# Second attention: a PSUM bank moved from exponent scores to maximum scores, with banks turning by a running count; SyncE issues the maxima first in both attention layers

### Which function is being tuned?

```python
# first attention (16 heads of 16; q, k with rotary embedding)
scores = jnp.einsum('bhqd,bhkd->bhqk', q, k) * scale
scores = jnp.where(causal, scores, jnp.finfo(jnp.float32).min)
ex = jnp.exp(scores - jnp.max(scores, axis=-1, keepdims=True))
attn = ex / (jnp.sum(ex, axis=-1, keepdims=True) + 1e-08)
o = jnp.einsum('bhqk,bhkd->bhqd', attn, v)
...
# second attention (16 query heads, one k and v for all)
scores = jnp.einsum('bhqd,bkd->bhqk', q, k) * scale
probs = jax.nn.softmax(scores, axis=-1)
out = jnp.einsum('bhqk,bkd->bhqd', probs, v)
return out @ Wo + bo
...
x = _layernorm(x + attention(x))
```

### What does the change do?

In the second attention two banks hold exp scores and three hold max scores, as in the first. The bank of a max part is now its running number in the batch modulo the number of banks, where it was its number in the head. So the wait for all earlier readers at a batch's first part, which exp scores had, is now with max scores. In both attentions SyncE's loads of a group's stacks, which stood at heads 4, 7, 11 and 15, move to heads 5, 9, 13 and 1 of the next batch, each behind the maxima of that head; the waits for the q and k stores move from head 4 to the first of these loads.

```diff
--- before.py
+++ after.py
@@ -178,7 +178,7 @@
 
 
 
-    E_BANKS, M_BANKS = (2, 3) if causal else (3, 2)
+    E_BANKS, M_BANKS = 2, 3
     row_parts = [(0, 0), (0, P), (1, 0), (2, 0)] if causal else [(qb, 0) for qb in range(TB)]
     NM = row_parts[-1][0] + 1
     last_of_part = [qb == TB - 1 or row_parts[qb + 1][0] != row_parts[qb][0] for qb in range(TB)]
@@ -195,8 +195,8 @@
     def e_bank(head, part):
         return (head * NE + part) % E_BANKS
 
-    def m_bank(part):
-        return part % M_BANKS
+    def m_bank(head, part):
+        return (head * NM + part) % M_BANKS
 
     with ExitStack() as ctx:
         def sb(n, shape, dt=F32):
@@ -327,10 +327,10 @@
                                 n = (bm * H + hm) * NM + part
                                 if col == 0:
 
-                                    at(pe, m_reduced, n - M_BANKS + 1)
+                                    at(pe, m_reduced, n if hm == 0 and part == 0 and not causal else n - M_BANKS + 1)
                                 w = (qb + 1) * P if causal else S
                                 kr = ks[0:MAX_ROW, hm, 0:w] if causal else ks[0:MAX_ROW, par if bm is b else 1 - par, :]
-                                mm = pe.matmul(m_ps[:, m_bank(part), col:col + w], qs[0:MAX_ROW, hm, qb * P:(qb + 1) * P],
+                                mm = pe.matmul(m_ps[:, m_bank(hm, part), col:col + w], qs[0:MAX_ROW, hm, qb * P:(qb + 1) * P],
                                                kr, start=True, stop=True)
                                 if last_of_part[qb]:
                                     mm.then_inc(m_scored, 1)
@@ -347,7 +347,7 @@
                             n = (b * H + s) * NE + bk
                             if bk not in done[:i]:
 
-                                at(pe, e_exped, n if s == 0 and bk == 0 and not causal else n - E_BANKS + 1)
+                                at(pe, e_exped, n - E_BANKS + 1)
                             kr = ks[:, s if causal else par, kb * P:(kb + 1) * P]
                             w = (S - q0) if causal else S
                             mm = pe.matmul(e_ps[:, e_bank(s, bk), col:col + w], kr, qs[:, s, q0:S], start=True, stop=True)
@@ -655,7 +655,7 @@
                                     dve.wait_ge(m_scored, n + 1)
                                 w = (qb + 1) * P if causal else S
                                 col = mx[:, hm * TB + qb:hm * TB + qb + 1]
-                                scores = m_ps[:, m_bank(part), first:first + w]
+                                scores = m_ps[:, m_bank(hm, part), first:first + w]
                                 if causal:
                                     ins = dve.tensor_tensor_reduce(junk[:, S * part + first:S * part + first + w], scores,
                                                                    mask[:, S - w:S], 1.0, MASKED, ALU.add, ALU.max, col)
@@ -775,24 +775,26 @@
                             if causal:
                                 sp.dma_start(k_dram[bass.ds(b + 1, 1)].rearrange("o r (e i) h t -> (o i h) (r e) t", e=2),
                                              k_parts.rearrange("p r e t -> p (r e) t").bitcast(F32)).then_inc(k_written, DMA)
-                                sp.wait_ge(k_written, (b + 2) * DMA)
                             else:
 
                                 at(sp, e_scored, b * H * NE)
                                 for n, r in enumerate((0, 1, 0)):
                                     sp.dma_start(ks[n * HD:(n + 1) * HD, 1 - par, :].bitcast(F32),
                                                  k_parts[:, r, :].bitcast(F32)).then_inc(ks_landed, DMA)
-                            sp.wait_ge(q_written, (b + 2) * DMA)
-                        if s in (4, 7, 11, 15) and exists(b + 1):
-
-                            gt = (4, 7, 11, 15).index(s)
-                            at(sp, e_scored, (b * H + gt * GH + GH) * NE)
-                            hs = slice(gt * GH, (gt + 1) * GH)
-                            for n, (rq, rk) in enumerate(((0, 0), (0, 1), (1, 0))):
-                                for dram, stack, r in ((q_dram, qs, rq), (k_dram, ks, rk))[:2 if causal else 1]:
-                                    sp.dma_start(stack[n * HD:(n + 1) * HD, hs, :].bitcast(F32),
-                                                 dram[bass.ds(b + 1, 1), r, :, hs, :].rearrange("o d h t -> (o d) h t")
-                                                 ).then_inc(stack_landed[gt], DMA)
+                        if s % GH == MAX_AT:
+                            bt, gt = (b + 1, g - 1) if g else (b, GROUPS - 1)
+                            if exists(bt):
+                                if gt == 0:
+                                    sp.wait_ge(q_written, (bt + 1) * DMA)
+                                    if causal:
+                                        sp.wait_ge(k_written, (bt + 1) * DMA)
+                                at(sp, e_scored, ((bt - 1) * H + gt * GH + GH) * NE)
+                                hs = slice(gt * GH, (gt + 1) * GH)
+                                for n, (rq, rk) in enumerate(((0, 0), (0, 1), (1, 0))):
+                                    for dram, stack, r in ((q_dram, qs, rq), (k_dram, ks, rk))[:2 if causal else 1]:
+                                        sp.dma_start(stack[n * HD:(n + 1) * HD, hs, :].bitcast(F32),
+                                                     dram[bass.ds(bt, 1), r, :, hs, :].rearrange("o d h t -> (o d) h t")
+                                                     ).then_inc(stack_landed[gt], DMA)
                         if s == 5 and exists(b - 1):
                             at(sp, y_evac, (b - 1) * 2)
                             sp.dma_start(xr[:], rows(x_in, b - 1)).then_inc(xr_landed, DMA)
```

### What did one profiled run look like?

How to read it: one execution, slowest core, us unless ns; L and a number is a source line. 1 busy time by engine, 2 the same in 40 slices (tenths; PEclk the granted TensorE clock), 3 DMA queues, 4 the chain that set the end, 5 groups by cost and what they waited for, 6 DMA issues and landing times. The chain is left out here.

```text
span 3713.5 us, 68083 instructions
## 1 busy us (share of the span) xinstructions
PE 2963.6 (80%) x18456; PEld 2134.6 (57%) x18456; DVE 2288.4 (62%) x6534; ACT 1813.0 (49%) x3390; POOL 1550.7 (42%) x1687
## 2 busy tenths in 40 slices
PE   5888888888876566299999418999999999996575
PEld 3656555565655455199999404555555555555575
DVE  4677777777754344344444456877777777774466
ACT  2555455555543222166666434665665666662154
POOL 5454545454426666388788530011110110113556
PEclk8999999999887777599999758999999999996588
DMA  4655465646524545488888873222232232213432
GB/s 101 112 112 110 92 126 98 125 90 127 91 74 161 176 165 173 128 141 144 142 142 145 200 243 67 69 64 53 62 76 53 58 79 53 58 48 115 152 105 86
DMA packets 297202, 410.13 MB, mean 110 GB/s; under 512 B 37534, under 2 KB 243871, under 8 KB 287648
## 3 DMA queue, kind: packets, MB, share of 16 engines
q1 hardware_dynamic: 238880, 317.43, 35.3%
q0 software_dynamic: 57984, 88.91, 11.9%
HBM read 214.31 MB, written 189.27 MB: 109 GB/s over the span
## 5 line engine op out<-in xcount | busy, mean ns | idle before, releaser
L479 ACT ACTIVATE l_probs<-l_ps_exp 128x512 f32<-128x512 f32 (+1 forms) x1792 | 959.6, 568 | 745.8 <-PE l_ps_exp L353 728.5
L333 PE MATMUL l_ps_max<-l_k_stack,l_q_stack 126*128 126x512 f32 (+3 forms) x2048 | 762.5, 408 | 108.0 <-DVE l_row_max L660 72.5
L663 DVE TENSOR_REDUCE l_row_max<-l_ps_max 128x1 f32<-128x512 f32 x1024 | 683.1, 687 | 247.4 <-PE l_ps_max L333 214.2
L353 PE MATMUL l_ps_exp<-l_q_stack,l_k_stack 128*128 128x512 f32 (+3 forms) x2048 | 710.9, 390 | 56.9 <-DMA l_q_stack<-l_max_parts 41.8
L333 PEld LDWEIGHTS l_ps_max<-l_k_stack,l_q_stack 126*128 126x128 f32 x2048 | 386.5, 199 | 455.2 <-DVE l_row_max L663 261.0
L660 DVE CUSTOM_DVE_ANT_0 l_junk<-l_ps_max,l_causal_mask 128x128 bf16<-128x128 f32 (+3 forms) x1024 | 459.4, 483 | 251.4 <-PE l_ps_max L333 237.0
L353 PEld LDWEIGHTS l_ps_exp<-l_q_stack,l_k_stack 128*128 128x128 f32 x2048 | 405.0, 198 | 266.4 <-ACT l_probs L479 101.5
L377 PE MATMUL l_ps_o<-l_probs,l_v_ones 128*32 128x512 f32 (+3 forms) x4096 | 496.1, 558 | 15.6 <-ACT l_o_raw L471 12.1
L697 POOL TENSOR_SCALAR_AFFINE_SELECT l_probs<-l_probs 128x384 f32<-128x384 f32 (+1 forms) x512 | 204.4, 422 | 408.0 <-ACT l_probs L479 407.6
L724 POOL TENSOR_TENSOR l_x_residual<-l_x_residual,l_b_out 128x1024 f32<-128x1024 f32 x32 | 76.4, 2387 | 678.8 <-DMA l_x_residual<-x 678.8
L1734 POOL DMA_INDIRECT e_sorted_rows<-e_x_rows,e_positions x256 | 266.8, 1042 | 168.2 <-issue 143.2
(11 more groups left out here) (306 smaller groups left out, 6647.1 us busy)
## 6 DMA issues: line engine op xcount, KB each, us to landing
l_q_stack<-l_q_stacked SPq DMA_DIRECT2D x384, 128.0 KB, 3.9
e_x_tile<-e_sorted_rows SPq DMA_DIRECT2D x272, 138.0 KB
l_q_stacked<-l_q_parts SPq DMA_DIRECT2D x32, 1024.0 KB, 5.3
l_k_stack<-l_k_stacked SPq DMA_DIRECT2D x192, 128.0 KB, 6.0
l_x_to_turn<-x SPq DMA_DIRECT2D x32, 512.0 KB, 5.1
l_k_stacked<-l_k_parts SPq DMA_DIRECT2D x16, 1024.0 KB, 4.5
l_x_residual<-x SPq DMA_DIRECT2D x32, 512.0 KB, 4.5
x<-l_y_out SPq DMA_DIRECT2D x32, 512.0 KB, 4.7
```

Of the source, the lines that this page charges most:

```text
L333: mm = pe.matmul(m_ps[:, m_bank(part), col:col + w], qs[0:MAX_ROW, hm, qb * P:(qb + 1) * P], kr, start=True, stop=True)
L353: mm = pe.matmul(e_ps[:, e_bank(s, bk), col:col + w], kr, qs[:, s, q0:S], start=True, stop=True)
L479: act.activation(probs[:, g % 2, j, c * S:c * S + width[c]], e_ps[:, e_bank(s, c), 0:width[c]], ACT.Exp, scale=SCALE).then_inc(e_exped, 1)
L663: ins = dve.tensor_reduce(col, scores, AX.X, ALU.max)
```

### How fast was the old version?

| what | value |
|---|---|
| median time of 3 runs | 3711.09 us |
| the profiled execution: its own time, its span | 3715.23 us, 3713.5 us |
| granted TensorE clock, mean | 0.882 of full speed |
| TensorE matmul busy | 2963.6 us (80%) |
| VectorE busy | 2288.4 us (62%) |
| ScalarE busy | 1813.0 us (49%) |
| GpSimd busy | 1550.7 us (42%) |
| row-max reductions, second attention (L663), 1024 of them | mean 687 ns |
| exponentials, both attentions (L479), 1792 of them | mean 568 ns |

### What did the forecast say?

The prediction took TensorE, issuing in order, to set the pace in both attentions. It summed 3711 + 75 (second attention) - 10 (first attention) = 3776, say 3770 us, range 3705 to 3820.

### What happened to the run time?

New time over old: 1.0781, so slower.

| | before | after |
|---|---|---|
| median time | 3713.1 us (4 runs, 3705.42 to 3715.33) | 4001.22 us (4 runs, 3998.61 to 4005.1) |
| first attention, up to the first row-max reduction of the second | 2241.9 us (with the mixture layer) | 2402.4 us |
| second attention, first to last of these reductions | 1090.3 us | 1209.2 us |
| the rest, to the end of the span | 381.3 us | 385.3 us |
| granted TensorE clock, mean | 0.882 | 0.872 |

The ratio is 1.0781, with a 95% interval of 1.0762 to 1.08: the kernel is 288 us slower. The second row of the table holds the first attention and the mixture layer. The first attention alone ends 163 us later: its last sums start at 1062.0 us before and at 1225.2 us after. So the loss has two places, 160.5 us by the end of the mixture layer, from the first attention, and 118.9 us in the second attention; 4 us more lie behind that.

The account below looks back on a forecast made before the run.

Parts of the forecast that it names:

- a net loss of 0.3 us per head: Second attention: exponent 2's wait for exponential 0 outweighs the third maxima bank's gain; over 256 heads +75 us.
- heads without a VectorE stall: Second attention: in heads that had no VectorE stall, following maxima and sums move back by some 0.5 us.
- The gain from the third maxima bank: Second attention, first maxima matmul: weights held 0.52 us by a VectorE reduction, about half exposed; the third bank removes it.
- the wait for the maxima goes: First attention: TensorE's waits for maxima issued behind six stack loads, about 43 us over the layer, should go.
- a new wait of 2 to 3 us per batch there, and a net of -10 us: First attention: fourth group's stacks move behind the 1 MB q store; head 12's maxima need them about 6 us later.
- The forecast way to the other side: Both attentions: third bank absorbs VectorE side-work stalls, ScalarE keeps flowing, 43 us return; about 3650 us, chance of faster 0.14.

### Why was the prediction wrong?

Forecast were 3770 us and slower; measured were 4001 us. The direction was right, the size was a fifth of the measured 288 us, and the failed steps are one in each layer.

**The main cause** is two separate losses. SyncE's new order alone (the stack loads behind the maxima, the last group's at head 1 instead of head 15) took 3875.5 us against 3714.2, 161 us, all in the first attention. The bank move alone took 3834.2 us, 120 us, in the second.

**Second attention: "a net loss of 0.3 us per head", +75 us. Right mechanism, too small a size.** The prediction said that with two banks for exp scores the third part of a head's exp scores (exponent 2) has to wait until ScalarE has exponentiated the first (exponential 0). The trace after shows just that, a weight load held 0.65 us and the matmul 0.23 us behind it, and the waits of TensorE for ScalarE go from 7.9 us to 88.7 us over the span. Issuing exponent 2 behind the sums, with the banks as moved, took all of it away: the program fell from 3834.2 to 3682.4 us, and the second attention from 1206.9 to 1059.5 us. Between the first and the last reduction TensorE was busy 1045.71 us before, 1098.32 us after and 1030.12 us with exponent 2 behind the sums, each time for 5486 or 5487 matmuls, so part of the loss shows as busy time and not as waits. The term that was mis-sized is the net per head: (1209.2 - 1090.3) / 256 is 0.46 us, where 0.3 was taken. The prediction itself put heads without a VectorE stall at 0.5 us, and took less than that for the mean of all heads; the measured mean is near that price. The gain from the third maxima bank was real, but small beside the loss. Where the exponents are apart it is worth 44 us: with exponent 2 behind the sums the old banks took 12 us more than the kernel before, the new ones 32 us less. That is 0.17 us a head, where the prediction credited about 0.26 us.

**First attention: "the wait for the maxima goes". Right.** They were issued behind six stack loads; TensorE's waits for them fell from 41.8 us to 0.5 us.

**First attention: "a new wait of 2 to 3 us per batch there, and a net of -10 us". Wrong, and the largest miss: +161 us.** The prediction saw that the fourth group's stacks move behind the 1 MB q store, and put the wait at 2 to 3 us without a term for the x load ahead of them or for the time of the six loads themselves. Even its own figures, 16 waits of 2 to 3 us less 43 us, give -11 to +5 us, and -10 is their favourable end. The wait was about 7 us in most batches, since the times add up. SyncE issued the six loads from 530.68 us on; up to 536 us, when TensorE needed them, the DMA engines moved 295 GB/s with the x load and the q store in front; then they stood at a busy share of 1.01 with 123 GB/s up to 541 us, and TensorE went on at 542.89. With the stacks sent ahead of the store, the wait at that head was 2.2 us and the program took 3793.1 us: so some 5 of the 7 us were what stood ahead of the loads. With this group back at head 15, and all else of SyncE's order new, the program took 34 us more than the kernel before instead of 161: 127 us hang on one of four groups. The Trainium skill, "DMA: Bandwidth & Descriptors", section "Queues, rings and completion order", says that on each DMA engine the descriptors of one issuing engine's row are taken in ring order. This trace agrees: TensorE waited 7 us for loads issued behind 1.5 MB, and 2.2 us for the same loads issued ahead of it.

**Left out altogether: the other groups, the clock, and ScalarE's eviction.** The first group's loads moved behind the maxima of head 5, and TensorE waits some 2.4 us for them at head 9 of nearly every batch. And a wait can cost more than its length. Behind the 7 us wait the granted clock stood at 0.50 for some 3 us. From 58 us to just ahead of the last sums TensorE was busy 872.30 us before (to 1060 us) and 910.59 us after (to 1223 us), 38 us more for the same 5696 matmuls. With the last group back at head 15 it was 874.82 us for 5692 (to 1085 us). The Trainium skill, "TensorE: Matmul & The Clock Gate", section "What's actually happening", says that an idle TensorE falls from 2.4 to 1.2 GHz and comes back with activity. This trace agrees: the granted clock was 1.00 before the idle 7 us, 0.50 behind them, and 1.00 from 546 to 550 us.

The third part is TensorE's waits for ScalarE to evict the sums (L471). They were 4.6 to 6.1 us in the runs with SyncE's old order and 23.4 to 25.2 us in all those with the new. In the kernel after, five of these waits take 3.8 to 4.1 us each, one in every second batch, and ahead of each ScalarE has stood about 6 us with nothing in the profile that it waits for; in the kernel before, it stands 2.6 to 3.2 us there. What holds ScalarE is not shown. One of the five, from the kernel after:

```profile
518.65 0.60 ACT L471 ACTIVATE l_o_raw<-l_ps_o 128x512 f32<-128x512 f32 x1 [6.15 <-issue]
...
519.30 1.94 PE L377 MATMUL l_ps_o<-l_probs,l_v_ones 128*32 128x512 f32 x8 [4.10 <-ACT l_o_raw L471]
```

The account of the first attention, over the whole layer: +162 us of waits for stacks (4.9 to 166.8), -41 us for the maxima, -15 us of waits for VectorE (72.5 to 58.0), +38 us of busy time, +18 us of waits for ScalarE's eviction (5.9 to 23.8), makes 162 us; the layer grew by 163 us, and the other waits changed by less than 5 us together.

The forecast way to the other side was 3650 us: the third maxima bank absorbs stalls that VectorE's side work (turns, splits, statistics) causes. It did not come about in the old order, where VectorE's whole waits did fall, from 22.4 to 3.0 us, but those for ScalarE rose by 81 us.

### What carries over to other kernels?

A bank taken from one reader to another is priced by TensorE's order: look for two matmuls to the same reader's banks issued closer together (here some 0.24 us) than that reader takes for one (some 0.6 us), and if there are such, part them (here by the sums) when the bank goes. Neither step did it alone: the bank alone cost 120 us, TensorE's new order alone 12 us, and both together saved 32 us. A move of loads behind others in one queue is priced by a timetable for each load: when it is issued, how many bytes are ahead, how long it takes itself, when it is needed. Do that for each load moved, not for the one whose wait is being removed, and add to a wait of some us the slower matmuls behind it.

### What did the runs show of the hardware?

The stack loads are slow for their size. In the run in which all of them had only the maxima ahead, each of the six loads of 128 KB landed 5.0 us (k) or 4.5 us (q) after its issue, by median. In the kernel after, the DMA engines were at a busy share of 1.01 with only 123 GB/s moved while such loads were under way (536 to 541 us). At 394 GB/s, which they moved from 530 to 536 us in the kernel before, with the q and k stores in flight, 0.8 MB would take an estimated 2 us. So a count of bytes at the queue's best rate makes such loads look harmless. By the code each stack load writes 16 partitions and each of the stores reads 128; no run changed this, so that it is the reason is not shown.

The first pair of matmuls behind a 7 us wait took 0.79 us in the steady batches (542.89), where such a pair without a wait takes 0.40 to 0.48 us. Behind waits of 2.2 to 2.5 us it took anything from 0.49 us (562.52, with the last group back) to 0.79 us (522.32, with the stacks ahead of the store).
